# Expert gelus in four sessions inside two chunks of a fused Mamba and mixture-of-experts kernel

## What was changed

Experts 0-3: their eight projections are spread over units of the third chunk on TensorE; ScalarE evicts each with Identity and the bias one unit later; the gelus run in place on 128 x 1024, two experts in one session, behind units 8 and 12, each session followed by the load of the exp table. Experts 4 and 5 get such a session behind unit 11 of the fourth chunk; 6 and 7 stay at its end. The MLP's gelus stay at the end of the third chunk. The order of the two PSUM banks follows. In the fourth chunk the skip add moves from unit 2 to unit 4, and the weighting of experts 0-3 from units 3-6 to units 5-8.

```diff
-WEIGH_SLOTS = [3, 4, 5, 6]
+WEIGH_SLOTS = [5, 6, 7, 8]
+EARLY_SLOTS = [3, 4, 5, 6, 7, 9, 10, 11]
+EARLY_GELU = {8: (0, 1), 12: (2, 3)}
+LATE_GELU = {11: (4, 5)}
...
-_up = {2: [("h", e, m) for e in range(4) for m in range(2)]}
+_early = [("h", e, m) for e in range(4) for m in range(2)]
...
-            2: ["router", "DT", "B", "C", "X", "Z", "outp", "combT", "var"] + _up[2][:4] + _fc1 + _up[2][4:],
+            2: ["router", "DT"] + _early[:4] + ["B", _early[4], "C", "X", "Z"] + _early[5:7] + ["outp", _early[7], "combT", "var"] + _fc1,
...
+                        if c == 2 and on(1, i) and u in EARLY_SLOTS:
+                            up(c, *_early[EARLY_SLOTS.index(u)][1:])
...
-                    if c == 2 and on(1, i):
-                        for e in range(2):
-                            up(c, e, 0)
-                            up(c, e, 1)
-                            if e == 0 and on(0, i):
-                                reduce(c, 3)
...
+                    if late and c == 2:
+                        reduce(c, 3)
...
-                    if c == 2 and on(1, i):
-                        for e in range(2, 4):
-                            up(c, e, 0)
-                            up(c, e, 1)
...
-                def hidden(e, m):
-                    f(hc[:, e, m, :], full(2, ("h", e, m)), ACT.Gelu, bias=col("moe_b1", 2 * e + m)).then_inc(sem["ga_evac"], 1)
+                def early_piece(n):
+                    _, e, m = _early[n]
+                    f(hc[:, e, m, :], full(2, _early[n]), ACT.Identity, bias=col("moe_b1", 2 * e + m)).then_inc(sem["ga_evac"], 1)
...
+                def gelus(c, experts, done):
+                    for e in experts:
+                        act.wait_ge(*after("ga_evac", i, (c, ("h", e, 1))))
+                        f(hc[:, e, :, :], hc[:, e, :, :], ACT.Gelu).then_inc(sem[done], 1)
...
+                        if c == 2 and on(1, i) and u - 1 in EARLY_SLOTS:
+                            early_piece(EARLY_SLOTS.index(u - 1))
...
+                        if on(1, i) and u in {2: EARLY_GELU, 3: LATE_GELU}.get(c, ()):
+                            if c == 2:
+                                gelus(c, EARLY_GELU[u], "early_gelu")
+                            else:
+                                gelus(c, LATE_GELU[u], "late_gelu")
+                            act.preload_act_table_set("natural_log_exp_and_others")
...
-                            if on(1, i):
-                                hidden(0, 0)
-                                hidden(0, 1)
                             affine(c)
-                            if on(1, i):
-                                hidden(1, 0)
-                                hidden(1, 1)
...
-                    if c == 2 and on(1, i):
-                        for _, e, m in _up[2]:
-                            if e > 1 or not late:
-                                hidden(e, m)
...
-                        for e in range(4, 8):
-                            act.wait_ge(*after("ga_evac", i, (3, ("h", e, 1))))
-                            f(hc[:, e, :, :], hc[:, e, :, :], ACT.Gelu).then_inc(sem["late_gelu"], 1)
+                        gelus(3, (6, 7), "late_gelu")
...
-                    dve.wait_ge(*after("ga_evac", i, (2, ("h", e, 1))))
+                    dve.wait_ge(*after("early_gelu", i, e))
...
-                        if late and u == {1: 1, 3: 2}.get(c):
+                        if late and u == {1: 1, 3: 4}.get(c):
```

More of the change, by code:

```diff
@@ L121 @@
     yn_aff=_pairs, skip_in=[(0, 0), (1, 0)], tail_sq=[(0, 1)], head_sq=[(0, -1)],
-    xs=[(0, -1)], topk_exp=[(0, 1)], late_gelu=[(e, 1) for e in range(4, 8)],
+    xs=[(0, -1)], topk_exp=[(0, 1)], late_gelu=[(e, 1) for e in range(4, 8)], early_gelu=[(e, 1) for e in range(4)],
     gd_evac=_gd, weighted=[(e, 2) for e in range(4, 8)], scan=_unit, hc_mul=_two, conv=[((c, k), lag) for c, lag in _prep_in for k in range(KC - 1)],
@@ L523, in one @@
                                 reduce(c, 3)
-                    if on(0, i) and not (c == 2 and on(1, i)) and not (c == 0 and late):
+                    if on(0, i) and not (late and c in (0, 2)):
                         reduce(c, 3)
```

## The computation

```python
def mamba(x, ...):                      # for each of 4 chunks of 64 channels
    ...
    a = exp(dt[..., None] * A)
    bx = dt[..., None] * Bm[:, :, None, :] * xc[..., None]
    h = a_t * h + b_t                   # the scan over positions
    y = einsum('bdn,bn->bd', h, c_t)
    ...
yn = gelu(layernorm(ym) @ W_fc1.T + b_fc1) @ W_fc2.T + b_fc2
ym = yn + skip_scale * xs
...
for e in range(E):                      # E = 8, the two chosen have combine != 0
    h = gelu(tokens @ w1[e] + b1[e])
    y = h @ w2[e] + b2[e]
    out = out + combine[:, e:e + 1] * y
```

## Where the time went without the edit

| | |
|---|---|
| median of 3 runs | 6858.73 us |
| the profiled execution | 6851.48 us |
| span of its profile | 6849.6 us |
| TensorE matmul busy | 4912.0 us (72%) |
| VectorE busy | 5459.5 us (80%) |
| ScalarE busy | 4148.1 us (61%) |
| GpSimd busy | 3388.8 us (49%) |
| DMA, share of 16 engines | 64.3% |
| mean granted TensorE clock | 0.826 |

### Profiler output for the unedited kernel

How to read it: one execution, slowest core, us unless ns; L and a number is a source line. 1 busy time by engine, 2 the same in 40 slices (tenths; PEclk the granted TensorE clock), 3 DMA queues, 4 the chain that set the end, 5 groups by cost and what they waited for, 6 DMA issues and landing times. The chain is left out here.

```text
span 6849.6 us, 51417 instructions
## 1 busy us (share of the span) xinstructions
PE 4912.0 (72%) x12674; PEld 1601.4 (23%) x12674; DVE 5459.5 (80%) x6068; ACT 4148.1 (61%) x7116; POOL 3388.8 (49%) x2532
## 2 busy tenths in 40 slices
PE   3567777777777776777777777767777777777678
PEld 0122222222222222222222222222222222222223
DVE  5887887788788787878878877788788788878883
ACT  4566556666666665666666665656666666656554
POOL 3554545554555544545445454455554454554451
PEclk7678788888888887888878888888888888888889
DMA  5766666666766666766666666666666666666671
GB/s 164 195 176 178 176 177 186 179 173 174 192 184 184 180 172 165 196 174 178 177 171 184 178 180 173 173 178 188 181 180 172 175 184 184 183 174 172 170 196 35
DMA packets 365843, 1200.31 MB, mean 175 GB/s; under 512 B 69040, under 2 KB 70096, under 8 KB 365288
## 3 DMA queue, kind: packets, MB, share of 16 engines
q1 hardware_dynamic: 365544, 1197.03, 64.3%
HBM read 1112.87 MB, written 83.89 MB: 175 GB/s over the span
## 5 line engine op out<-in xcount | busy, mean ns | idle before, releaser
L987 POOL TENSOR_TENSOR dd<-dd,bs 128x512 f32<-128x512 f32 x2048 | 2738.6, 1347 | 2310.7 <-DMA dd<-spill 2306.9
L825 DVE TENSOR_TENSOR_SCAN pa<-pa,state,dd 128x512 f32<-128x512 f32 x2048 | 2587.0, 1278 | 526.4 <-ACT pa L598 469.0
L598 ACT ACTIVATE pa<-dd,small_s 128x512 f32<-128x512 f32 x2048 | 1381.4, 685 | 379.3 <-DMA dd<-spill 349.1
L794 DVE TENSOR_TENSOR hy<-pa,cs 128x1024 f32<-128x1024 f32 x1024 | 1246.1, 1217 | 19.4 <-DVE pa L825 0.5
L389 PE MATMUL ga<-tn_s,w_s 128*128 128x512 f32 x2048 | 1081.4, 668 | 30.1 <-ACT gl L584 20.5
L409 PE MATMUL gd<-hc,w_s 128*128 128x512 f32 x2048 | 1033.4, 638 | 44.3 <-DVE hc L831 44.3
L593 ACT ACTIVATE state<-pa 128x2 f32<-128x2 f32 x1024 | 172.2, 168 | 1012.1 <-DVE hy L794 1011.1
L381 PE MATMUL py<-hy,red_s 128*32 128x512 f32 x4096 | 672.1, 735 | 156.1 <-DVE hy L794 156.1
L409 PEld LDWEIGHTS gd<-hc,w_s 128*128 128x128 f32 x2048 | 396.7, 202 | 654.7 <-issue 585.1
L389 PEld LDWEIGHTS ga<-tn_s,w_s 128*128 128x128 f32 x2048 | 394.6, 206 | 618.5 <-issue 464.4
L1008 POOL TENSOR_TENSOR v<-v,xcs 128x512 f32<-128x512 f32 x128 | 162.2, 1267 | 742.4 <-DVE v L855 742.4
(11 more groups left out here) (135 smaller groups left out, 6147.3 us busy)
## 6 DMA issues: line engine op xcount, KB each, us to landing
dd<-spill SPq DMA_DIRECT2D x2048, 384.0 KB, 5.5
dd<-spill SPq DMA_DIRECT2D x2048, 128.0 KB, 7.2
spill<-v SPq DMA_DIRECT2D x128, 512.0 KB
xn_s<-in_x SPq DMA_DIRECT2D x32, 512.0 KB, 12.1
x_s<-in_x SPq DMA_DIRECT2D x32, 512.0 KB, 10.7
out_y<-fin_s SPq DMA_DIRECT2D x64, 256.0 KB, 5.2
w_s<-in_w SPq DMA_DIRECT2D x2, 2048.0 KB
wf_s<-in_wf SPq DMA_DIRECT2D x1, 256.0 KB
```

Source lines behind the costliest of these rows:

```text
L598: f(pa[:, u % 4, :], dd[:, u % SLOTS, 0, :], ACT.Exp, scale=col("A", group(u)[2])).then_inc(sem["exp"], 1)
L794: tt(hy[:, at:at + 2, :], pa[:, 2 * j % 4:2 * j % 4 + 2, :], cs[:, c % 2, :].unsqueeze(1).to_broadcast([P, 2, T]), ALU.mult).then_inc(sem[ ...
L825: nc.vector.tensor_tensor_scan(pa[:, u % 4, :], pa[:, u % 4, :], dd[:, u % SLOTS, 1, :], state_at(i % PER_IMAGE, n), ALU.mult, ALU.add).th ...
L987: tt(at, at, bs[:, c % 2, :], ALU.mult).then_inc(sem["bx"], 1)
```

## A guess before measuring

VectorE's chain of scans, fed by ScalarE's exps, was taken to set the time. Seam net 2 us and fourth chunk 3 less 1 gave some 4 us a tile, 32 x 4 = 128, less a little: 6740 us, between 6640 and 6860.

## Measured

New time over old: 0.9938, so faster.

The changed kernel takes 6816.27 us (median of 4 runs, 6814.79 to 6827.10) against 6859.43 us of the kernel before beside it: a ratio of 0.9938, with a 95% interval of 0.9920 to 0.9955. That is 43 us, or 1.3 us a tile, where 119 us were forecast.

What follows compares the result with a forecast made beforehand.

Steps and rivals of the forecast that it cites:

- The seam: Between third and fourth chunk: without eight expert gelus and their projections, ScalarE ends 7.1 us sooner; net 2 us a tile.
- The price in the third chunk: Third chunk: two sessions, each 2.1 us open beyond two covering scans, and eight mostly hidden evictions cost 5 us a tile.
- the late split in the fourth chunk: Fourth chunk: shorter end session and unwaited first weighting win 3 of 4.89 us, less 1 for the session inside.
- The other side: Third chunk becomes ScalarE-bound, all 14.8 us delay its end; loses some 5 us a tile, 7010 us; slower 0.20.

## Afterwards

### Why the prediction was right in direction and wrong in size

**The seam.** I forecast that taking the eight expert gelus out of the seam between the third and fourth chunk would free 7.1 us a tile there. VectorE's wait for the exp fell from 14.77 to 7.04 us a tile, and the unit that holds it from 19.94 to 10.77. This held, but a part of it is time that VectorE had already lost in the third chunk: with no sessions there, it stood 10.36 us at the seam. And one term was short. I gave some 4 us to the MLP's four gelus; in the changed trace they run from the table load's end at 3111.21 to 3117.24, 6.0 us (5.6 as a mean), since they wait for TensorE's projections. A table of windows (us; busy time of each engine with its instructions; then the granted clock, DMA share and GB/s), first of the kernel before:

```profile
3108.00:3122.00 14.00, 12.23 (x38) 3.89 (x36) 12.51 (x11) 10.95 (x17) 11.78 (x9) 0.79 0.98 257
3122.90:3126.80 3.90, 3.85 (x9) 1.34 (x9) 0.00 (x0) 2.54 (x4) 3.76 (x4) 1.00 1.03 261
```

and of the changed kernel:

```profile
3098.00:3109.90 11.90, 4.03 (x18) 0.65 (x18) 8.50 (x8) 11.78 (x16) 6.63 (x6) 0.81 0.91 229
3109.90:3112.80 2.90, 2.83 (x4) 1.17 (x4) 2.10 (x3) 1.99 (x3) 2.90 (x3) 0.50 0.77 237
3112.80:3116.60 3.80, 3.71 (x6) 1.25 (x4) 0.00 (x0) 1.43 (x3) 3.66 (x4) 0.62 0.09 23
```

Before, TensorE was busy 12.23 of the 14 us ahead, with the experts' projections, and the MLP's projections ran at a granted clock of 1.00, the 2.4 GHz level. Now it is busy 4.03 of 11.9 us ahead and they begin at 0.50, the 1.2 GHz level. As a mean over 27 tiles the eight matmuls of the MLP's projections ran at 0.99 before and at 0.62 after, and took 3.96 and 6.10 us from the first to the last: where TensorE's work was moved away, the clock of what stayed fell.

**The price in the third chunk was worked out wrongly.** I wrote that two scans with their exps ahead cover 2.56 us of a session of 4.66 and that the chunk pays 5 us for its two sessions. It paid 8.76 (44.34 to 53.10). What a session delays is not only the next exp, it is whatever ScalarE runs behind it. The first session stood ahead of the eviction of the convolution's halo, and VectorE's convolution waited 3.41 us for it; the second stood ahead of the exp of unit 15, 2.87 us. A third part I had not counted: VectorE's instructions became longer, 46.2 us busy in the chunk against 44.3. With the first session one unit later the wait for the halo and the longer instructions went away, and the kernel took 6718.9 us instead of 6816.3, even though 2.3 us a tile came back at unit 15. In the whole kernel the two sessions cost less than in their chunk: left out altogether, with the gelus of experts 0-3, they gave back 163 us, 5.1 us a tile, since 3.7 us were lost again at the seam. So the 5 us of the forecast are met by luck: the cover that they were worked out from was not there, and a return at the seam that they did not have made up for it.

**The main cause of the small gain** is thus the two sessions in the third chunk: with the waits and the longer instructions that they brought, that chunk became 8.8 us a tile longer, which took back most of the 10.05 us that the fourth gained. Without them the kernel took 6653.4 us, 206 us less than the kernel before, and they take back 163 of these. It is the table loads that make the sessions too long. With copies in place of the four gelus of a tile's experts 0-3, passes of the same 1.05 us without the four loads (5.13 us a tile), the kernel took 6647.6 us, 5.4 us a tile less. Leaving the sessions out altogether gave no more, since ScalarE then waits at the seam for an input behind GpSimd's queue. The rival, that projections and evictions spread over the units lengthen the chunk, falls with this last kernel: they were all there, and the third chunk was back at 44.4 us. (These two kernels were timed once each.)

The Trainium skill, "ScalarE: Activation LUTs", section "Table sets: the hidden batching unit", advises to batch activation calls by table set; the run without the loads agrees, with 169 us for four loads a tile, though the change as a whole split a batch and still gained 43 us. Its section "What ACT_TABLE_LOAD costs" gives 1283 ns for a load and about as much again for a drain; the rows here show the 1283 ns, and 20 ns or less between a load and the instruction ahead of it or behind it, so no drain of that size.

**The step that failed is the late split in the fourth chunk: it was wrong in sign.** I forecast that splitting the gelus of experts 4-7 into a session inside the chunk and one at its end wins 3 us by the shorter end session and loses 1 by the session inside, 2 us a tile won. With the split alone undone the kernel took 6788.7 us, 28 us less: it loses 0.9 us a tile. The end session is 1.9 us shorter, but begins 3.1 us later in the round, 5.79 us behind its first scan against 2.65. In the changed trace TensorE stands behind an eviction that follows the inner session, and the last two projections of the late experts, and their evictions, come after that. The group of TensorE's instructions that waits there, in the changed kernel and then with the split undone:

```profile
L392 PE MATMUL ga<-combT,sele_s 24*128 24x512 bf16 x128 | 54.6, 427 | 110.9 <-ACT hc L579 110.9
```

```profile
L392 PE MATMUL ga<-combT,sele_s 24*128 24x512 bf16 x128 | 50.6, 395 | 6.7 <-ACT hc L579 4.6
```

These waits are 3.5 us a tile with the split and 0.1 without it; that they are all of the delay is read from the traces and was not tried by itself. VectorE did get its first weighting without a wait, and then stood for TensorE's reduction and for the exp, 4.6 us, where it stood 5.1 for the first gelu before the change and 3.8 with the split undone.

**The other side and the sum.** The way to a loss that I named, all of 14.8 us showing in the third chunk, did not come: 8.8 did. (Less the 9.1 us returned, 14.8 would have made 5.7 us a tile and 7040 us, not the 5 and 7010 that I wrote.) The forecast sum of 4 us a tile came out at 1.3. With the late split undone the kernel is 71 us below the kernel before, 2.2 us a tile, where the terms for the seam and the third chunk had said 7.1 - 5 = 2.1. That agreement is luck: by the trace the fourth chunk then gains 10.5 us (59.87 to 49.36), the third loses 8.9 (44.34 to 53.19) and the other two gain 0.9. So the third chunk's sessions, which cost in all what I had counted for them, keep the gain small, and what is missing against the forecast is the late split, 2 us counted and 0.9 lost.

### What to carry to other kernels

Work that is moved out of a stall into the middle of a stream is paid by what stands behind it in that engine's order: look for the next consumer of each delayed result, not only for the queue that has slack, and place it behind the last eviction that somebody waits for. A wait put in ahead of another wait is partly given back there, so price it by the whole kernel with and without it: here 8.8 us in the chunk were 5.1 in all. A group that needs another activation table carries two loads, so splitting it in four multiplies the fixed part; count the loads against the wait they replace. What is left in the old place should be costed anew, as it may have lived off the work that left, as TensorE's granted clock here went from 1.00 to 0.50.

### What the runs showed of the hardware

VectorE's small operations waited for GpSimd's product to end. These are timeline rows of the changed kernel, VectorE and then GpSimd:

```profile
3091.40 1.03 DVE L963 TENSOR_TENSOR comb<-comb,c 128x32 f32<-128x32 f32 x1
...
3093.49 0.51 DVE L966 CAST c<-comb 128x32 bf16<-128x32 f32 x1
...
3095.11 0.90 DVE L969 TENSOR_TENSOR c<-comb,c 128x32 bf16<-128x32 f32 x1
```

```profile
3091.11 1.27 POOL L986 TENSOR_TENSOR dd<-dd,bs 128x512 f32<-128x512 f32 x1 [9.37 <-DMA dd<-spill]
3092.69 1.27 POOL L986 TENSOR_TENSOR dd<-dd,bs 128x512 f32<-128x512 f32 x1 [0.31 <-DMA dd<-spill]
3094.68 1.28 POOL L986 TENSOR_TENSOR dd<-dd,bs 128x512 f32<-128x512 f32 x1 [0.72 <-DMA dd<-spill]
```

Each of the three ends within 0.05 us of the product that was running: 3092.43 and 3092.38, 3094.00 and 3093.96, 3096.01 and 3095.96. In all 32 tiles those of them that began while a product ran (26, 30 and 28) ended 0.04 to 0.05 us behind it. The first took 0.176 us in the kernel before and again with the session one unit later, where no product ran beside it, and 0.866 us as a mean here. They are seen as longer instructions and not as waits, so they show in VectorE's busy time and in no list of waits: the three make 51 us of the 83 by which it grew. The scans, which read `pa` from PSUM, took at most 1.293 us in the changed kernel, whether GpSimd was at work when they began (1005 of 2048) or not. The Trainium skill, "SBUF — State Buffer", section "Who interferes with whom", says that a VectorE instruction with two SBUF inputs contends with a GpSimd instruction that reads SBUF, that a cast can contend in a 2-port mode, and that their shared port pair is an exclusive lock; the ends agree with it, though no row shows in which mode the cast ran.
